# Four attention layers on one core: the planner gets a second table of priorities, for single steps, and a look-ahead rule

## The chip, the cores and the metric

The kernel runs on one core of a Trainium2 chip. The metric is the device time in microseconds (us) of one execution. The kernel before took 495.99 us, the median of 3 runs (495.36 to 499.28). Its five compute queues are PE (matmuls), DVE and ACT (vector and scalar work), POOL and SP. SP does no arithmetic here: it issues the DMA transfers.

## The reference

`x` is 2 batches of 512 rows of 128 numbers, the context 2 batches of 77 rows. Four layers follow each other:

```
x = L0(x, ctx)   # two quantised attentions (self "a1", cross "a2"), then a gated GELU MLP ("ff0")
x = L1(x, ctx)   # cross attention "l1", 16 heads, residual, layer norm
x = L2(x, ctx)   # causal self attention "sa", cross attention "ca", ReLU MLP "ff2", a layer norm after each
x = L3(x, ctx)   # causal cross attention "l3", 8 heads, residual, layer norm
```

A float attention computes `softmax(q k^T * scale) v` per head in full float precision. For a self attention each of 4 query tiles of 128 rows meets up to 512 keys, for a cross attention 77.

## The kernel before, in words

**Work.** The two batches (b = 0 and 1) run as two staggered streams on one core, so that one stream's layer covers the waits of the other's. The program first describes everything as *steps*: a tuple such as `("rows", "sa", 0, 1, 3, 0)` with an engine, an estimated cost, the steps that must come before it, and the PSUM place that it takes or gives back. There are 652 steps on PE, 571 on DVE, 328 on ACT, 186 on POOL and 53 on SP.

**A float attention layer** of one batch goes like this. `turn` (PE, L998) and `take` (ACT) transpose the rows; `project` and `kv` (PE, L1018, L1141, L1144) make q, k and v. q and k are each split into three bf16 parts: `high` (ACT), then `low`, `middle`, `lower` (DVE, L1470, L1482, L1489). `select` (PE, L1170) arranges the parts in PSUM, and `lay` (ACT L1686, DVE L1500) copies them to the tiles that the scores read (BIG for q, KS for k). Heads go in groups of four, `i` = 0 to 3. For each group `rows` (PE, L1197, in the self attention with a mask matmul L1201) computes scores, and `row_max` (DVE, L1536, L1532, for the cross attentions L1539) takes their maxima; `shift` (DVE, L1552, L1554), `shift_turn` (PE, L1213), `shift_take` (ACT, L1695) and `shift_stack` (a DMA from SP) bring the maxima back as rows of an operand. Only then can `tile` (PE, L1229) compute the shifted scores, `tile_exp` (ACT, L1723) their exponentials, `sum` (PE, L1248) the product with v, `group` (ACT), `return` (PE, L1260) and `divided` (DVE) the finished heads. `turn`, `take`, `out` (PE, L1098) and `add` (DVE, L1447) project them back; a layer norm is `stats` (DVE, L1303 to L1315), `root` (POOL, L1763), `center` (DVE, L1335) and `final` (DVE, L1353).

**The gated MLP of layer 0** is `chunk` (PE, L1112, L1114), `gelu` (ACT), `gated` (DVE, L1456), `mlp_out` (PE, L1127). In the quantised attention a unit's last steps are `round` (POOL, L1804), `ptrans` (PE, L1065), `pttake` (DVE, L1428) and `pv` (PE, L1087).

**What sets the order.** `Plan.schedule` places the steps one by one on a modelled clock. Among all open steps it takes the one that can start first; where two could start at the same time the more urgent one wins. Urgency is the length of the longest path of steps that hangs on a step, plus two entries of the table `BONUS`: one for its kind, layer and batch, one for its group, layer and batch. The result is one fixed list of steps per engine, and each engine then works strictly through its list, waiting on semaphores. Where the model sees PE idle for 0.7 or more, `fill_gaps` puts matmuls of nothing into a free PSUM place (L981, "fillers" below; nobody reads them).

**PSUM.** Scores, selects and tiles need one of three pairs of banks (PAIR), small results a single bank (MBb or half of a pair), `sum` the bank PVb. A step that takes a place waits until its last reader is done.

## Time and profile before

| | |
|---|---|
| runs | 495.99 us median, 495.36 to 499.28 |
| the profiled execution | 496.4 us, of which 494.6 us are its span |
| PE busy | 420.7 us (85%), 4220 instructions |
| DVE busy | 388.4 us (79%) |
| ACT busy | 335.6 us (68%) |
| POOL busy | 182.0 us (37%), nearly all before 210 us |
| mean granted clock of TensorE | 0.986 |

A `busy` sum counts an engine's own work only. The quantised attentions end at about 208 us; what follows are the float layers. In a timeline row the numbers are the start, the duration, the engine, the line and operation, and in square brackets how long the engine sat idle before it and what ended that. The granted clock is a share of full speed: 1.00 is 2.4 GHz, 0.50 is 1.2 GHz.

### The profile page before, as it was taken

How to read it: one execution, taken by the hardware profiler on the slowest of the kernel's cores; microseconds unless marked ns; L12 is line 12 of the kernel's file. 1: busy time of each engine (PE TensorE's matmuls, PEld its weight loads, DVE VectorE, ACT ScalarE, POOL GpSimd, SP SyncE). 2: the span in 40 equal slices, each digit the busy share in tenths (PEclk: the TensorE clock that was granted, in tenths of full speed). 3: DMA queues.
4: the chain of work that ended last, by engine and by line, in shares of the span. 5: the costliest groups of instructions: out<-in, count | busy, mean ns of one | idle time of the engine just before them, and what ended most of it. 6: DMA issues, size and time to landing. Idle time of an engine off the chain costs nothing.

```text
span 494.6 us, 11867 instructions
## 1 busy us (share of the span) xinstructions
PE 420.7 (85%) x4220; PEld 264.5 (53%) x4242; DVE 388.4 (79%) x894; ACT 335.6 (68%) x852; POOL 182.0 (37%) x337
## 2 busy tenths in 40 slices
PE   5977777777778777989999989999999999998893
PEld 4655444554546645564654445656665545575551
DVE  6899999999998768555556899768873786697747
ACT  1797998978899999524777704784758577813371
POOL 7288888788888788610000000000000000121101
PEclk9999998999999999999999999999999999999987
DMA  6809401000000000000000000000000000000001
GB/s 231 341 16 271 127 1 58 2 2 2 1 2 3 1 3 3 1 1 1 3 2 4 2 0 3 3 1 1 3 3 2 2 3 3 3 1 0 4 3 42
DMA packets 6834, 14.29 MB, mean 29 GB/s; under 512 B 1956, under 2 KB 5108, under 8 KB 6260
## 3 DMA queue, kind: packets, MB, share of 16 engines
q1 hardware_dynamic: 6776, 13.54, 8.6%
q8 instruction: 34, 0.56, 0.5%
q14 instruction: 24, 0.20, 0.1%
HBM read 12.50 MB, written 0.52 MB: 26 GB/s over the span
## 4 chain that ended last, share of the span: by engine, by line
PE 33%; DVE 13%; issue 5%; ACT 5%; POOL 4%; POOLq 0%; DVEq 0%; ACTq 0%
PE PVb L1248 7%; PE PAIR L1229 5%; DVE NM L1536 4%; PE PAIR L1170 4%; PE PAIR L1197 3%; POOL SCRATCH L1804 2%; DVE NM L1539 2%; PE MBb L1260 2%; PE MBb L1127 1%; ACT SCRATCH L1723 1%; POOL RS L1763 1%; PE PAIR L1114 1%; ACT EB L1723 1%; ACT BIG L1686 1%; DVE X L1447 1%
## 5 line engine op out<-in xcount | busy, mean ns | idle before, releaser
L1804 POOL TENSOR_SCALAR SCRATCH<-EB,RW 128x512 f16<-128x512 f32 (+1 forms) x224 | 124.1, 554 | 18.1 <-POOL RW L1791 0.2
L1646 ACT ACTIVATE EB<-PAIR,NM 128x512 f32<-128x512 f32 (+1 forms) x256 | 126.4, 509 | 4.2 <-issue 1.0
L1763 POOL TENSOR_TENSOR RS<-VE,HALF 128x4 f32<-128x4 f32 x16 | 18.7, 1169 | 261.9 <-DVE VE L1313 137.2
L1393 DVE TENSOR_REDUCE MX<-PAIR 128x2 f32<-128x1024 f32 x64 | 77.7, 1216 | 2.6 <-PE PAIR L1044 1.8
L1065 PE MATMUL PAIR<-IDH,SCRATCH 128*128 128x128 f16 (+1 forms) x640 | 48.6, 221 | 15.4 <-POOL SCRATCH L1804 9.0
L1428 DVE TENSOR_SCALAR SCRATCH<-PAIR 128x1024 bf16<-128x1024 f16 (+1 forms) x80 | 54.0, 680 | 4.5 <-PE PAIR L1065 4.4
L1646 ACT ACTIVATION_READ_ACCUMULATOR EB<-PAIR,NM 128x1 f32 x256 | 52.7, 206 | 0.0
L1065 PEld LDWEIGHTS PAIR<-IDH,SCRATCH 128*128 128x128 f16 (+1 forms) x640 | 37.9, 102 | 25.8 <-POOL SCRATCH L1804 19.8
L1229 PE MATMUL PAIR<-BIG,KS 116*77 116x512 bf16 (+4 forms) x180 | 49.0, 353 | 2.5 <-ACT EB L1723 0.7
L1197 PE MATMUL PAIR<-KS,BIG 112*128 112x77 bf16 (+4 forms) x420 | 42.8, 231 | 6.4 <-DVE NM L1536 1.5
L1536 DVE TENSOR_REDUCE NM<-PAIR 128x2 f32<-128x1024 f32 (+2 forms) x44 | 41.1, 976 | 8.7 <-PE PAIR L1201 8.6
L1044 PE MATMUL PAIR<-BIG,SCRATCH 128*128 128x512 bf16 x106 | 38.7, 392 | 9.7 <-ACT EB L1646 7.3
L1723 ACT ACTIVATE EB<-PAIR 77x1024 f32<-77x1024 f32 (+3 forms) x44 | 38.0, 908 | 12.1 <-PE PAIR L1232 9.8
L1686 ACT CAST BIG<-PAIR 112x1024 bf16<-112x1024 f32 x24 | 23.8, 1015 | 27.6 <-PE PAIR L1170 27.5
L1723 ACT ACTIVATE SCRATCH<-PAIR 77x1024 f32<-77x1024 f32 (+3 forms) x43 | 37.5, 914 | 5.8 <-PE PAIR L1232 3.4
L1539 DVE TENSOR_REDUCE NM<-PAIR 128x8 f32<-128x616 f32 x40 | 30.4, 795 | 12.9 <-PE PAIR L1197 12.8
L981 PE MATMUL PAIR<-MASK,IDB 128*128 128x256 bf16 x245 | 34.5, 286 | 4.9 <-DMA MASK<-in_masks_c 4.9
L1170 PE MATMUL PAIR<-PARTS,BIG 32*112 32x512 bf16 (+1 forms) x384 | 34.5, 324 | 2.5 <-DVE BIG L1500 1.2
L1197 PEld LDWEIGHTS PAIR<-KS,BIG 112*128 112x128 bf16 x420 | 24.2, 100 | 22.1 <-DVE NM L1536 5.3
L1729 ACT COPY OP<-PVb 128x512 f32<-128x512 f32 x28 | 16.3, 583 | 26.6 <-PE PVb L1248 26.5
L1634 ACT ACTIVATE NM<-MX,QSc 128x2 f32<-128x2 f32 (+1 forms) x80 | 24.2, 302 | 12.8 <-DVE MX L1393 11.8
L1084 PE MATMUL PVb<-SCRATCH 128*128 128x8 bf16 x512 | 22.2, 167 | 10.8 <-DVE SCRATCH L1428 10.6
(156 smaller groups left out, 824.2 us busy)
## 6 DMA issues: line engine op xcount, KB each, us to landing
BIG<-in_zeros_c SPq DMA_DIRECT2D x1, 2048.0 KB, 11.5
V<-in_v_c SPq DMA_DIRECT2D x1, 2048.0 KB
BIG<-in_zeros_c SPq DMA_DIRECT2D x1, 1792.0 KB, 6.8
Rrows<-in_rows SPq DMA_DIRECT2D x1, 1024.0 KB, 16.2
W<-in_weights SPq DMA_DIRECT2D x1, 960.0 KB
BIG<-in_selectors SPq DMA_DIRECT2D x1, 672.0 KB, 3.8
SCRATCH<-in_zeros_c SPq DMA_DIRECT2D x1, 616.0 KB, 12.5
X<-in_x SPq DMA_DIRECT2D x2, 256.0 KB, 3.2
```

Of the source, the lines that this page charges most:

```text
L1044: ins = pe.matmul(pair_of(("scores", g))[:, i, :], q, KBD[:, b, heads[i], :], start=True, stop=True)
L1065: last = pe.transpose(th[0:L.key_rows, m * P:(m + 1) * P], PQ[:, g % NR, i, j * width:(j + 1) * width], IDH[:, :])
L1170: last = pe.matmul(banks[0:SHIFT_ROW, m, at:at + n], selector(L, w, slot, part)[rows], PARTS[rows, i, part, 0:n], start=(part == 0), stop= ...
L1197: last = pe.matmul(out, QS[0:SHIFT_ROW, b, column_of(L, h), t * P:(t + 1) * P], KS[0:SHIFT_ROW, b, h, 0:n], start=True, stop=not masked)
L1229: last = pe.matmul(out, KS[0:r, b, h, k * P:k * P + kn], QS[0:r, b, column_of(L, h), lo:SEQ], start=True, stop=not L.causal)
L1393: ins = dve.tensor_reduce(MX[:, g % NR, 0:2], banks[:, :, :], AX_X, ALU.max)
L1428: dve.tensor_scalar(PT[0:kn, g % 2, :], half_of(("ptrans", g))[0:kn].bitcast(F16), ROUND_HALF + 255.0, ROUND_HALF, ALU.min, ALU.subtract). ...
L1536: ins = dve.tensor_reduce(NM[:, b, i % 2, heads, c], src[:, :, 0:(c + 1) * P], AX_X, ALU.max, negate=True)
L1539: ins = dve.tensor_reduce(NM[:, b, i % 2, heads, :], pair_of(key)[:, :, 0:QT * CTX].rearrange("p m (t c) -> p m t c", t=QT), AX_X, ALU.max ...
L1646: ins = act.activation(E[:, r, bank, at:at + L.keys], banks[:, bank, at:at + L.keys], ACT.Exp, bias=NM0[:, r, i:i + 1], scale=Scalar.scale ...
L1723: act.activation(dst, src, ACT.Exp, scale=L.scale).then_inc(*tile_exp_ready.tick((name, b, i, k, p)))
L1804: ins = pool.tensor_scalar(PQ[:, r, bank, at:at + L.keys], E[:, r, bank, at:at + L.keys], RW[:, r, i:i + 1], ROUND_HALF, ALU.mult, ALU.add)
```

## The change

The program computes the same instructions. `BONUS` gets other numbers for the float layers, with magnitudes up to 3120 where the largest was 1498. A second table, `STEP_BONUS`, has numbers for 116 single steps. And a rule is added: when the next step in time belongs to an engine named in `LOOKAHEAD`, and the modelled clock has reached 185, the most urgent of that engine's steps which could start within the given time is taken, even if another is ready first. It names only SP, with 0.6.

```
+STEP_BONUS = {
+    ('chunk', 'ff0', 1, 0): 2906, ('chunk', 'ff0', 1, 1): 2924, ('chunk', 'ff0', 1, 2): 2215,
...
+    ('row_max', 'sa', 0, 1, 1, 0): 662, ('row_max', 'sa', 0, 1, 1, 1): 671, ('row_max', 'sa', 0, 1, 2, 1): 5,
...
+}
+LOOKAHEAD_FROM, LOOKAHEAD = 185.0, {'SP': 0.6}
...
+        urgency = {k: (u - STEP_BONUS.get(k, 0.0), i) for k, (u, i) in urgency.items()}
         self.start, self.end = {}, {}
...
-            best = None
+            found = []
...
-                rank = (when + switch, urgency[key])
-                if best is None or rank < best[0]:
-                    best = rank, key, when + switch + s["cost"], place
-            _, key, end, place = best
+                found.append((when + switch, urgency[key], key, place))
+            when, _, key, place = min(found, key=lambda f: f[:2])
             s = steps[key]
+            ahead = LOOKAHEAD.get(s["engine"], 0.0) if when >= LOOKAHEAD_FROM else 0.0
+            if ahead:
+                near = [f for f in found if steps[f[2]]["engine"] == s["engine"] and f[0] < when + ahead]
+                when, _, key, place = min(near, key=lambda f: f[1])
+                s = steps[key]
+            end = when + s["cost"]
```

**What moves.** Every engine has the same steps as before. Up to the end of the quantised attentions the lists agree, but for a few filler counts. From there 343 of the 652 PE steps stand at another position, 221 of 571 on DVE, 177 of 328 on ACT, none on POOL. On SP four neighbouring pairs of `shift_stack` transfers change places. The fillers in the float part go from 119 to 84: 65 become 17 up to the end of the cross attention `ca`, and 54 become 67 after it. In the changed kernel the line numbers of `build` are higher by 60.

**The first place** is PE at the change from layer 0 to layer 1. Here L1127 (L1187 after) is `mlp_out` of batch 0, L1065 (L1125) `ptrans`, L1170 (L1230) the selects of q, six matmuls each, and L1112 (L1172) the first chunk of batch 1. Before:

```order
L1065 MATMUL PAIR<-IDH,SCRATCH 77x128 x8
L1127 MATMUL MBb<-W,OP 128x128 x16
L1087 MATMUL PVb<-SCRATCH 128x8 x16
L998 MATMUL PAIR<-IDF,X 128x128 x4
L998 MATMUL PAIR<-IDF,N 128x128 x4
L1018 MATMUL MBb<-HT,W 128x512
L1098 MATMUL PAIR<-W,HT 128x128 x4
L981 MATMUL PAIR<-MASK,IDB 128x256 x30
L1170 MATMUL PAIR<-PARTS,BIG 112x512 x12
L998 MATMUL PAIR<-IDF,N 128x128 x4
L1170 MATMUL PAIR<-PARTS,BIG 112x512 x6
```

and after the change:

```order
L1187 MATMUL MBb<-W,OP 128x128 x16
L1147 MATMUL PVb<-SCRATCH 128x8 x8
L1125 MATMUL PAIR<-IDH,SCRATCH 77x128 x8
L1147 MATMUL PVb<-SCRATCH 128x8 x8
L1058 MATMUL PAIR<-IDF,X 128x128 x4
L1147 MATMUL PVb<-SCRATCH 128x8 x8
L1078 MATMUL MBb<-HT,W 128x512
L1058 MATMUL PAIR<-IDF,N 128x128 x4
L1041 MATMUL PAIR<-MASK,IDB 128x256 x5
L1158 MATMUL PAIR<-W,HT 128x128 x4
L1041 MATMUL PAIR<-MASK,IDB 128x256 x4
L1230 MATMUL PAIR<-PARTS,BIG 112x512 x24
```

`mlp_out` has moved ahead of the last transposes, all four selects stand together, and of 30 fillers before them 9 are left.

**The same place on DVE.** L1470, L1482 and L1489 split q of batch 0; L1447 is `add` of batch 1, L1303 to L1315 its `stats`. Before:

```order
L1470 SCALAR_TENSOR_TENSOR REM<-MBb,C,PARTS 128x512
L1447 TENSOR_TENSOR X<-X,PAIR 128x512
L1482 CAST PARTS<-REM 128x512
L1303 BN_STATS ST<-X 128x6 x4
L1307 BN_AGGR MV<-ST 128x2 x4
L1315 TENSOR_SCALAR VE<-MV 128x4
L1489 TENSOR_TENSOR PARTS<-REM,PARTS 128x512
```

and after:

```order
L1530 SCALAR_TENSOR_TENSOR REM<-MBb,C,PARTS 128x512
L1542 CAST PARTS<-REM 128x512
L1549 TENSOR_TENSOR PARTS<-REM,PARTS 128x512
L1507 TENSOR_TENSOR X<-X,PAIR 128x512
L1363 BN_STATS ST<-X 128x6 x4
```

The three split steps now stand together, ahead of the other batch's `add` and `stats`.

**The second place** is DVE at the entry to the self attention `sa` of batch 0. KS casts are `lay` of k (two for each step), NM reductions `row_max`, and the first SP pair closes group 0. Before:

```order
L1500 CAST KS<-PAIR 64x2x512
L1500 CAST KS<-PAIR 48x2x512
L1500 CAST KS<-PAIR 64x2x512
L1500 CAST KS<-PAIR 48x2x512
L1536 TENSOR_REDUCE NM<-PAIR 128x2 x5
L1532 TENSOR_REDUCE NM<-PAIR 128x4
L1536 TENSOR_REDUCE NM<-PAIR 128x2 x4
L1552 CAST SP<-NM 128x2x2x4
L1554 TENSOR_TENSOR SP<-NM,SP 128x2x2x4
```

and after:

```order
L1560 CAST KS<-PAIR 64x2x512
L1560 CAST KS<-PAIR 48x2x512
L1622 RECIPROCAL RD<-MBb 128x16
L1627 TENSOR_TENSOR N<-MBb,RD 128x4x32
L1596 TENSOR_REDUCE NM<-MBb 128x2
L1596 TENSOR_REDUCE NM<-PAIR 128x2 x3
L1592 TENSOR_REDUCE NM<-MBb 128x4
...
L1612 CAST SP<-NM 128x2x2x4
L1614 TENSOR_TENSOR SP<-NM,SP 128x2x2x4
L1596 TENSOR_REDUCE NM<-PAIR 128x2 x3
```

The second `lay` of k (for groups 2 and 3) has moved behind 14 row maxima. On PE, in the same way, the selects of that half of k and `out` of layer 1 stood ahead of the first `rows`, and now follow the rows of two groups; and the first `tile` of group 0 stood behind 20 `rows` steps (all of groups 0 and 1, seven each, and six of groups 2 and 3), and now stands behind 14.

## Rows read from the trace of the kernel before

**Rows 1.** The page's first part: span, and PE's busy time.
```profile
span 494.6 us, 11867 instructions
PE 420.7 (85%) x4220; PEld 264.5 (53%) x4242; DVE 388.4 (79%) x894; ACT 335.6 (68%) x852; POOL 182.0 (37%) x337
```
**Rows 2.** Busy us by stretch: PE, PEld, DVE, ACT, POOL; granted clock, DMA share, GB/s.
```profile
205.70:226.00 20.30, 17.53 (x194) 13.71 (x193) 11.65 (x27) 4.78 (x7) 4.28 (x7) 1.00 0.01 2
226.00:280.00 54.00, 51.91 (x407) 28.16 (x408) 33.15 (x82) 38.43 (x51) 1.02 (x1) 1.00 0.01 2
280.00:301.00 21.00, 18.08 (x147) 10.16 (x145) 20.81 (x27) 4.92 (x6) 0.00 (x0) 1.00 0.01 2
301.00:350.00 49.00, 47.42 (x481) 28.63 (x482) 38.03 (x74) 33.37 (x49) 1.01 (x1) 1.00 0.01 2
350.00:386.00 36.00, 34.48 (x354) 21.22 (x358) 22.45 (x49) 25.14 (x39) 1.04 (x1) 1.00 0.01 3
386.00:432.00 46.00, 42.51 (x451) 24.07 (x444) 34.09 (x107) 33.34 (x49) 3.14 (x3) 1.00 0.01 3
432.00:494.60 62.60, 49.64 (x411) 31.57 (x409) 46.04 (x143) 22.05 (x29) 8.56 (x7) 0.92 0.03 10
```
**Rows 3.** The same, fillers (L981) alone: PE, PEld; clock, DMA share, GB/s.
```profile
205.70:226.00 20.30, 3.93 (x33) 3.17 (x33) 1.00 0.01 2
280.00:301.00 21.00, 3.22 (x22) 1.90 (x22) 1.00 0.01 2
432.00:494.60 62.60, 7.22 (x54) 5.00 (x54) 0.92 0.03 10
```
**Rows 4.** Timeline of PE at the change from layer 0 to layer 1.
```profile
207.67 0.64 PE L1065 MATMUL PAIR<-IDH,SCRATCH 128*77 128x128 f16 x8 [0.19 <-POOL SCRATCH L1804]
208.15 3.79 PE L1127 MATMUL MBb<-W,OP 128*128 128x128 f32 x32
...
215.97 3.44 PE L981 MATMUL PAIR<-MASK,IDB 128*128 128x256 bf16 x30
219.34 1.58 PE L1170 MATMUL PAIR<-PARTS,BIG 32*112 32x512 bf16 x12
...
226.02 1.10 PE L1112 MATMUL PAIR<-HT,W 128*128 128x512 f32 x2 [0.23 <-DVE NM L1539]
```
**Rows 5.** Timeline of DVE at the same place.
```profile
216.01 0.75 DVE L1470 SCALAR_TENSOR_TENSOR REM<-MBb,C,PARTS 128x512 f32<-128x512 f32 x1 [2.48 <-ACT PARTS L1676]
216.67 0.68 DVE L1447 TENSOR_TENSOR X<-X,PAIR 128x512 f32<-128x512 f32 x1
217.38 0.43 DVE L1482 CAST PARTS<-REM 128x512 bf16<-128x512 f32 x1
...
219.12 0.68 DVE L1489 TENSOR_TENSOR PARTS<-REM,PARTS 128x512 bf16<-128x512 f32 x1
```
**Rows 6.** Timeline of DVE at the entry to the self attention.
```profile
279.74 4.95 DVE L1500 CAST KS<-PAIR 64x1024 bf16<-64x1024 f32 x4 [0.55 <-PE PAIR L1170]
284.72 5.21 DVE L1536 TENSOR_REDUCE NM<-PAIR 128x2 f32<-128x1024 f32 x5
...
293.64 0.19 DVE L1552 CAST SP<-NM 128x16 bf16<-128x16 f32 x1
```
**Rows 7.** Timeline of PE: the first tile of the self attention.
```profile
301.03 0.38 PE L1229 MATMUL PAIR<-BIG,KS 116*128 116x512 bf16 x1 [0.23 <-DVE NM L1536]
```
**Rows 8.** All roots on POOL (ns min/median/max), then the longest, and DVE after it.
```profile
L1763 POOL TENSOR_TENSOR RS<-VE,HALF x16: 1007/1024/2966, 8.0 to 489.8; 128x4 f32<-128x4 f32 x16
...
456.29 2.97 POOL L1763 TENSOR_TENSOR RS<-VE,HALF 128x4 f32<-128x4 f32 x1 [10.72 <-DVE VE L1313]
...
458.31 0.79 DVE L1539 TENSOR_REDUCE NM<-PAIR 128x8 f32<-128x616 f32 x1
```
**Rows 9.** Stretches of 4 us around the one fall of the clock late in the kernel.
```profile
466.00:470.00 4.00, 3.21 (x45) 1.87 (x44) 1.87 (x3) 2.50 (x3) 0.00 (x0) 1.00 0.02 5
470.00:474.00 4.00, 3.61 (x33) 2.74 (x31) 2.18 (x5) 2.66 (x4) 0.00 (x0) 0.59 0.02 4
```

More of the change, by code:

```diff
@@ L158 @@
     ('', 'a1', 0): -28, ('', 'a1', 1): -13, ('', 'a1_o', 0): -123, ('', 'a1_o', 1): 49, ('', 'a2', 0): -63,
-    ('', 'a2', 1): -17, ('', 'a2_o', 0): 54, ('', 'a2_o', 1): 14, ('', 'ca', 0): -654, ('', 'ca', 1): 838,
-    ('', 'ca_o', 0): -17, ('', 'ca_o', 1): -5, ('', 'ca_x', 0): 259, ('', 'ca_x', 1): 36, ('', 'ff0', 0): 26,
[5 rows of a table removed]
-    ('', 'sa_o', 1): -50, ('', 'sa_x', 0): 9, ('', 'sa_x', 1): 680, (0, 'ca', 0): -17, (0, 'ca', 1): 190,
[73 rows of a table removed]
-    ('take', 'a2_o', 0): 12, ('take', 'a2_o', 1): 12, ('take', 'ca_o', 0): 5, ('take', 'ca_o', 1): 113,
@@ L241 @@
-    ('take', 'ca_x', 0): 181, ('take', 'ca_x', 1): 122, ('take', 'ff2_x', 1): -24, ('take', 'l1_o', 0): 101,
-    ('take', 'l1_o', 1): 36, ('take', 'l1_x', 0): 100, ('take', 'l1_x', 1): 48, ('take', 'l3_x', 0): 21,
-    ('take', 'l3_x', 1): -20, ('take', 'ln1', 0): -76, ('take', 'ln1', 1): -77, ('take', 'ln2', 0): 71,
-    ('take', 'ln2', 1): 142, ('take', 'ln3', 0): -104, ('take', 'ln3', 1): -63, ('take', 'sa_o', 0): 100,
-    ('take', 'sa_x', 0): 12, ('take', 'sa_x', 1): -14, ('tile', 'ca', 0): 14, ('tile', 'ca', 1): 442,
[3 rows of a table removed]
@@ L249 @@
-    ('turn', 'a1_o', 1): -52, ('turn', 'a2_o', 0): -66, ('turn', 'ca_o', 0): -36, ('turn', 'ca_o', 1): -8,
-    ('turn', 'ca_x', 0): 313, ('turn', 'ca_x', 1): 25, ('turn', 'ff2_x', 0): -52, ('turn', 'ff2_x', 1): 19,
[3 rows of a table removed]
-    ('turn', 'sa_o', 0): 24, ('turn', 'sa_o', 1): 4, ('turn', 'sa_x', 0): -9, ('turn', 'sa_x', 1): 373,
-    ('values', 'ca', 0): 281, ('values', 'ca', 1): 102, ('values', 'l1', 0): 261, ('values', 'l1', 1): 30,
-    ('values', 'l3', 0): -134, ('values', 'l3', 1): -33, ('values', 'sa', 0): -10, ('values', 'sa', 1): -58,
-}
+    ('', 'a2', 1): -17, ('', 'a2_o', 0): -600, ('', 'a2_o', 1): 786, ('', 'ca', 0): -1319, ('', 'ca', 1): 1258,
@@ new lines @@
+    ('', 'ca_o', 0): 2859, ('', 'ca_o', 1): 336, ('', 'ca_x', 0): 532, ('', 'ca_x', 1): -831, ('', 'ff0', 0): 462,
[5 rows of a table added]
+    ('', 'sa', 0): -1433, ('', 'sa', 1): -754, ('', 'sa_o', 0): -1101, ('', 'sa_o', 1): -1011, ('', 'sa_x', 0): -130,
[84 rows of a table added]
+    ('take', 'ca_o', 0): 507, ('take', 'ca_o', 1): -1388, ('take', 'ca_x', 0): 1339, ('take', 'ca_x', 1): 98,
[3 rows of a table added]
+    ('take', 'ln3', 0): -481, ('take', 'ln3', 1): 245, ('take', 'sa_o', 0): -122, ('take', 'sa_o', 1): -433,
+    ('take', 'sa_x', 0): 930, ('take', 'sa_x', 1): -1584, ('tile', 'ca', 0): 1223, ('tile', 'ca', 1): 1112,
[4 rows of a table added]
@@ new lines @@
+    ('turn', 'a1_o', 1): -52, ('turn', 'a2_o', 0): 407, ('turn', 'a2_o', 1): 66, ('turn', 'ca_o', 0): 66,
+    ('turn', 'ca_o', 1): 1210, ('turn', 'ca_x', 0): 1624, ('turn', 'ca_x', 1): 336, ('turn', 'ff2_x', 0): -929,
[3 rows of a table added]
+    ('turn', 'ln3', 1): -903, ('turn', 'sa_o', 0): -215, ('turn', 'sa_o', 1): -763, ('turn', 'sa_x', 0): 264,
+    ('turn', 'sa_x', 1): -186, ('values', 'ca', 0): 56, ('values', 'ca', 1): 71, ('values', 'l1', 0): 261,
+    ('values', 'l1', 1): 30, ('values', 'l3', 0): 591, ('values', 'l3', 1): 1025, ('values', 'sa', 0): 236,
@@ L260 @@
+    ('values', 'sa', 1): 535,
+}
+STEP_BONUS = {
+    ('chunk', 'ff0', 1, 0): 2906, ('chunk', 'ff0', 1, 1): 2924, ('chunk', 'ff0', 1, 2): 2215,
+    ('chunk', 'ff0', 1, 3): 1963, ('final', 'l1', 1): -1600, ('gated', 'ff0', 1, 3): 544, ('kv', 'l3', 1): -1483,
+    ('out', 'sa', 1): 2992, ('ptrans', 77): -5, ('ptrans', 79): -222, ('return', 'ca', 1, 2): -2126,
[34 rows of a table added]
+    ('turn', 'sa_x', 0): 393, ('values', 'sa', 0): -1065,
+}
+LOOKAHEAD_FROM, LOOKAHEAD = 185.0, {'SP': 0.6}
 class Plan:
```

214 rows, old and new, of tables (BONUS, STEP_BONUS) are left out of this document.

## The prediction, on record before the changed kernel ran

> **What bounds the kernel now.** I read the page's busy shares first: PE is busy 420.7 of 494.6 us, more than any other engine [rows 1]. That is a mean over stages, and the change touches only the float part, so next I cut that part into stretches [rows 2]. From 226 to 432 us PE is busy 92% and more in every stretch but one, at full clock. The float layers up to the end of `ca` are thus bound by the amount of PE work, and the order can only win there what PE does *not* work. That is idle time plus fillers [rows 3], since a filler is a wait with matmuls of nothing in it. Stretch by stretch (length less busy, plus fillers where the rows have them):
>
> - 205.7 to 226 us, layer 0 to layer 1: 2.77 idle + 3.93 fillers = 6.7 us of 20.3.
> - 280 to 301 us, entry to the self attention: 2.92 + 3.22 = 6.1 us of 21. DVE is busy 20.81 of the 21, ACT only 4.92: here DVE is the bound.
> - the four other stretches from 226 to 432 us: idle 2.1 + 1.6 + 1.5 + 3.5 = 8.7 us of 185.
> - 432 to 494.6 us, the tail: 13.0 idle + 7.2 fillers = 20.2 us of 62.6. It is a chain of dependent steps of the last batch (MLP, layer 3, last norm, store), not an amount of work.
>
> The first two hold 12.8 us of waiting in 41 us. The last look, at the timelines, asks who causes them [rows 4 to 7].
>
> **The change, part by part.**
>
> *A. Layer 0 to layer 1.* PE issues 30 fillers for 3.44 us and then the selects of q at 219.34 [rows 4]. Their last operand, `lower`, is written by DVE at 219.12 + 0.68 = 219.80, though `low` began at 216.01: the `add` and `stats` of the other batch stand between [rows 5]. In the new order the three steps follow each other: 216.01 + 0.75 + 0.43 + 0.68 = 217.9, which is 1.9 us earlier. The second term is `mlp_out`. It starts at 208.15 behind a transpose (0.64 us) that itself had to wait for POOL [rows 4]; now it stands ahead of both, with three fillers (0.11 us each, from 3.44/30) before it, so it starts about 0.9 us earlier, and everything behind it (`add`, transpose, projection, `high`, `low`) moves along. Sum 2.8 us. Removing the whole wait would give 6.7, and nothing comes if the other batch's chain (stats, root, scale, first chunk at 226.02) is what counts. But that chain does not lose either: its `stats` come 0.43 + 0.68 = 1.1 us later behind the split steps and 0.9 us earlier through `mlp_out`, and of the work that PE did between its transpose and its first chunk, a select and four `rows` steps, only two `rows` steps are left there. I take **-3.0 us**, ends 0 and -6.7.
>
> *B. Entry to the self attention.* DVE lays all of k in 4.95 us, and its first row maximum starts at 284.72. Ten maxima later, at 293.64, `shift` of group 0 follows, and the first tile runs at 301.03 [rows 6, 7]. Half of these casts, 2.5 us, now stand behind the maxima of two groups, and on PE two selects (1.58 us for two in rows 4) and one `out` leave the place ahead of the first rows. So the first maximum comes at least 2.5 us earlier, up to 4. `shift` then is due near 290, and the tile follows it at once on PE where it stood behind six more `rows` steps, each of which waits for a DVE maximum of about 1 us (5.21/5). The first tile should thus run some 7 us earlier, and ACT, idle for 16 of 21 us, gets its exponentials while DVE is still at the maxima. DVE's own sum is unchanged, so the gain is what PE and ACT now do beside it: all 6.1 us at best; nothing if DVE stays the bound also after 301 us, where it is busy 38 of 49. That last is far from full, so I take three quarters: **-4.5 us**.
>
> *C. The rest up to 432 us.* 8.7 us idle in 185 [rows 2]. The order differs in nearly every place, and the planner has 65 fillers before and 17 now in this whole part, which says only where it expects gaps. I take -1.0, ends +3 and -3.
>
> *D. The tail.* The same steps in nearly the same order. One swap counts: `center` now directly follows `stats` of the last norm before layer 3, and the `lay` and a row maximum (0.79 us) that stood ahead of `final` change place with it. There the root took 2.97 us beside the cast, where the median of 16 is 1.02 [rows 8]. If it becomes short, `final` comes about 0.9 us earlier. Against that stand 13 more fillers, 1.5 us. I take 0, ends -0.9 and +1.5.
>
> *Edits that cost nothing.* POOL's list is unchanged. The look-ahead moves four pairs of small DMAs on SP, each pair along with the groups whose tiles are now in that order; SP has nothing else to do there, DMA share 0.01 [rows 2]. Without that cover one transfer would wait for its neighbour, some tenths of a us.
>
> *New waits.* The engines keep strictly to their lists, and every deviation of real durations from the planned ones costs. The stretches that are now full of work have 8.7 idle in 185, 4.7%. The 41 us of A and B, once filled, should have as much: 1.9 us, of which A's and B's terms, taken short of their ends, hold a part. I add **+1.5 us**.
>
> Sum: -3.0 - 4.5 - 1.0 + 0 + 1.5 = -7.0 us. The profiled execution took 496.4 us in all (span 494.6), so 489.4; the median of the runs is 0.4 lower. Forecast **489.0 us**, -1.4%.
>
> *Row against rule.* In all stretches up to 432 us the clock was granted in full, 2.4 GHz, the one with 33 fillers included [rows 2]. The Trainium skill ("TensorE: Matmul & The Clock Gate", section "What's actually happening") says that the throttled state is the default and that activity releases it, which speaks against an order that drops 48 of 65 fillers. By the trace these stretches keep their clock; by the rule some could lose it, and that is the third rival.
>
> **The rivals.**
>
> 1. *DVE keeps the self attention.* The earlier tiles only bring PE sooner to a point where it waits for later maxima, and B is given back but for 0.5, as is C. For: DVE 20.81 of 21 us. Against: 38 of 49 and 22 of 36 in the next stretches [rows 2]. 496.4 - 3.0 - 0.5 + 1.5 - 0.4 = 494.0; with half of B, 492.2. I put it at 492.5.
>
> 2. *Slower: the batches block each other in the self attention.* The new PE list runs all eight selects of batch 1 and many of its `rows` between tiles of batch 0. Each select holds a bank pair until its `lay` is done (on DVE 2.5 us for a k half), and tiles need the same pairs. If PE waits there as it did from 280 to 301 us, 6.1 in 21, for half of the 85 us from 301 to 386, that is 12.3 us where now some 1.6 are idle in such a half: +10.7, and 496.4 + 10.7 - 3.0 - 4.5 + 1.5 - 0.4 = 500.7. Slower at all begins when this mechanism costs more than the 7.0 of the sum. Against: in the same stretches DVE and ACT have 24 and 26 us free.
>
> 3. *The clock falls in the body.* In the tail it did: 4 us at a mean of 0.59 after a stretch with PE busy 3.21 of 4 [rows 9]. 0.59 means 0.82 of the 4 us at 1.2 GHz, so 1.6 us of PE work lost. Two or three such spells in a part bound by PE work give 489.0 + 3.2 to 4.8: 493.
>
> 4. *More than forecast.* A and B in full but for the 1.5, C at -3, D at -0.9: 496.4 - 6.7 - 6.1 - 3 - 0.9 + 1.5 - 0.4 = 480.8; with A half way, about 483.
>
> 5. *The order does not matter,* as the waits only move: 495 to 496. Against: the two large waits have causes in the lists themselves, a foreign `add` and `stats`, and a `lay` that nothing needed yet.
>
> **How the numbers follow.** 1% is 5 us, so "faster" means below 491.0 and slower above 501; about so much can a measurement of this kernel tell from no change. Chances: forecast 0.56 (own range 486 to 491.5, 0.51 of it below 491.0), rival 1 0.16 (0.03 of it below 491), rival 2 0.07, rival 3 0.05, rival 4 0.11, rival 5 0.05. Faster 0.51 + 0.03 + 0.11 = 0.65, slower 0.05 of rival 2, rounded up to 0.07 for stalls that I did not see; same 0.28. The range 484.0 to 494.5 takes in the forecast, rivals 1 and 3 and a part of 4; outside stay rival 2, 5 and the low half of 4, a little under 0.2.
>
> **What would show it.** A: the four selects at about 216.5 us in one block, the first chunk of batch 1 near 223 instead of 226.02, fillers of that place about 1 us. B: first row maximum of `sa` 2.5 to 4 us earlier relative to the lay of q, first tile about 10 us behind it instead of 16, PE's idle time and fillers in those 21 us below 2.5. C: idle shares of 3 to 5% as now. D: from `turn` of the last batch's `ca` output to the end, 61 us as now. The prediction is wrong if PE's idle time between 290 and 390 us grows by more than it shrank before, if the clock shows stretches below 1.00 before 432 us, or if the tail is longer.

## The result: 484.0 us, and the profile after

The changed kernel took 483.97 us, the median of 4 runs (483.12 to 484.86). The kernel before, run beside it, took 496.47 (495.36 to 499.28). The ratio is 0.974 with a 95% interval of 0.9695 to 0.9785. The forecast was 489.0, with a range from 484.0 to 494.5. The direction was right, but the gain, 12.5 us, was nearly twice the 7.0 of the sum, and the time lies at the lower edge of the range, just outside it. The profiled execution took 483.7 us, of which 481.9 are its span.

The page of the changed kernel, first part, answers to [rows 1]:

```profile
span 481.9 us, 11805 instructions
PE 415.3 (86%) x4187; PEld 265.0 (55%) x4209; DVE 389.0 (81%) x894; ACT 335.6 (70%) x852; POOL 180.4 (37%) x337
```

PE's busy sum fell by 5.4 us. Of that, 4.7 us are fillers: the groups of their line sum up to 52.7 us before (378 matmuls) and 48.0 now (345). The number of other matmuls is the same (3842), and DVE's and ACT's sums hardly differ. So nearly all of the 12.7 us by which the span is shorter came out of waiting.

Where they came out is read best between landmarks that both kernels have. I take the starts of `add` on DVE (L1447, after L1507): `add a2 0`, which lies ahead of every moved step, then `add ff0 1`, `add l1 0`, `add l1 1`, `add sa 1`, `add ca 1` and the end of the span. The kernel before, busy us by stretch, columns as in [rows 2]:

```profile
190.31:239.08 48.77, 43.66 (x355) 29.23 (x353) 27.31 (x72) 26.47 (x78) 17.32 (x40) 1.00 0.01 2
239.08:260.69 21.61, 20.69 (x215) 11.68 (x213) 14.69 (x34) 14.64 (x20) 0.00 (x0) 1.00 0.01 2
260.69:296.03 35.34, 31.93 (x237) 15.86 (x234) 29.44 (x58) 20.00 (x25) 1.02 (x1) 1.00 0.01 2
296.03:392.74 96.71, 92.26 (x959) 57.02 (x959) 70.46 (x146) 61.06 (x92) 2.05 (x2) 1.00 0.01 2
392.74:436.87 44.13, 41.33 (x390) 22.26 (x388) 33.10 (x99) 31.95 (x46) 3.29 (x3) 1.00 0.01 3
436.87:494.60 57.73, 44.77 (x390) 28.78 (x390) 41.96 (x133) 21.47 (x28) 8.41 (x6) 0.91 0.04 11
```

Its fillers (L981) alone, where they changed most, columns as in [rows 3]:

```profile
190.31:239.08 48.77, 6.95 (x57) 5.12 (x54) 1.00 0.01 2
260.69:296.03 35.34, 2.40 (x16) 1.35 (x16) 1.00 0.01 2
296.03:392.74 96.71, 1.42 (x10) 0.89 (x10) 1.00 0.01 2
```

The same stretches of the changed kernel, and then its fillers (L1041) alone:

```profile
189.53:237.75 48.22, 43.35 (x363) 29.62 (x362) 31.09 (x80) 26.28 (x79) 16.78 (x40) 0.96 0.01 2
237.75:257.34 19.59, 19.19 (x185) 10.88 (x184) 12.86 (x29) 14.72 (x21) 0.00 (x0) 1.00 0.01 3
257.34:288.25 30.91, 27.80 (x210) 14.95 (x210) 25.19 (x52) 18.10 (x24) 1.05 (x1) 1.00 0.01 2
288.25:385.45 97.20, 95.28 (x1019) 60.49 (x1016) 78.12 (x159) 65.92 (x97) 3.03 (x2) 0.98 0.01 2
385.45:424.75 39.30, 37.29 (x322) 19.87 (x321) 27.94 (x88) 29.30 (x42) 3.36 (x3) 1.00 0.01 3
424.75:481.90 57.15, 44.57 (x403) 27.99 (x401) 42.56 (x135) 21.38 (x28) 7.62 (x6) 0.95 0.04 11
```

```profile
189.53:237.75 48.22, 4.89 (x36) 3.11 (x34) 0.96 0.01 2
257.34:288.25 30.91, 0.71 (x5) 0.49 (x5) 1.00 0.01 2
288.25:385.45 97.20, 0.00 (x0) 0.00 (x0) 0.98 0.01 2
```

The first number behind a stretch is its length. Before less after: 0.78 ahead of the change, then 0.55, 2.02, 4.43, -0.49, 4.83 and 0.58, sum 12.7. The fourth stretch, both batches' self attention, did not get shorter. It got fuller: PE works 95.28 of 97.20 us without one filler, where it had worked 92.26 less 1.42 of fillers. That is 4.4 us more, of which 1.2 us are the same work done at a lower clock (the experiments on the clock below have the profile without that). Counted in matmuls without fillers, 70 more run in this stretch (1019 instead of 949) and 68 fewer in the next (322 instead of 390), and that is where the length shows. **A stretch can earn its gain in one place and pay it out in the next.**

Place A on PE, answering to [rows 4]: the selects (L1230) stand at 216.03 instead of 219.34, three in a block and the fourth behind a wait for a bank pair that ACT must free.

```profile
216.03 1.55 PE L1230 MATMUL PAIR<-PARTS,BIG 32*112 32x512 bf16 x18
218.63 0.85 PE L1230 MATMUL PAIR<-PARTS,BIG 32*112 32x512 bf16 x6 [1.06 <-ACT BIG L1746]
219.59 1.10 PE L1257 MATMUL PAIR<-KS,BIG 112*128 112x77 bf16 x16
220.50 1.11 PE L1058 MATMUL MBb<-IDF,N 128*128 128x128 f32 x4
221.41 1.25 PE L1257 MATMUL PAIR<-KS,BIG 112*128 112x77 bf16 x16
222.49 1.44 PE L1172 MATMUL PAIR<-HT,W 128*128 128x512 f32 x2
```

The timeline of DVE at the entry to the self attention, answering to [rows 6], and that of PE at the first tile, answering to [rows 7]:

```profile
271.03 1.23 DVE L1560 CAST BIG<-PAIR 112x1024 bf16<-112x1024 f32 x1
273.27 2.46 DVE L1560 CAST KS<-PAIR 64x1024 bf16<-64x1024 f32 x2 [0.52 <-PE PAIR L1230]
277.21 0.69 DVE L1596 TENSOR_REDUCE NM<-MBb 128x2 f32<-128x512 f32 x1 [0.87 <-PE MBb L1261]
...
284.80 0.19 DVE L1612 CAST SP<-NM 128x16 bf16<-128x16 f32 x1
```

```profile
289.30 0.23 PE L1289 MATMUL MBb<-BIG,KS 116*128 116x128 bf16 x1
```

Half of k is laid (2.46 us instead of 4.95), ten maxima follow, `shift` comes at 284.80 instead of 293.64, the first tile 11.7 us earlier. Counted from `add a2 0` in each profile, `shift` is 8.1 us earlier and the tile 10.95.

### The profile page after: what moved, and what is told of

It reads as the page before. It is cut to its first block, busy times and chain, and to the rows that moved or that the text cites. A ratio compares the mean times of both kernels' runs of the same rounds, so it can differ in the third digit from the quotient of the medians.

```text
span 481.9 us, 11805 instructions
## 1 busy us (share of the span) xinstructions
PE 415.3 (86%) x4187; PEld 265.0 (55%) x4209; DVE 389.0 (81%) x894; ACT 335.6 (70%) x852; POOL 180.4 (37%) x337
## 4 chain that ended last, share of the span: by engine, by line
PE 44%; DVE 21%; ACT 13%; issue 12%; POOL 8%; DMA 1%; POOLq 0%; DVEq 0%; ACTq 0%
PE PVb L1308 7%; ACT EB L1706 6%; POOL SCRATCH L1864 6%; DVE MX L1453 5%; PE PAIR L1289 5%; PE PAIR L1257 5%; PE PAIR L1230 4%; DVE SCRATCH L1488 3%; PE PAIR L1174 2%; DVE NM L1599 2%; PE PAIR L1125 2%; PE PAIR L1172 2%; PE MBb L1187 2%; DVE NM L1596 2%; ACT SCRATCH L1783 2%
## 5 line engine op out<-in xcount | busy, mean ns | idle before, releaser
L1864 POOL TENSOR_SCALAR SCRATCH<-EB,RW 128x512 f16<-128x512 f32 (+1 forms) x224 | 122.7, 548 | 18.1 <-POOL RW L1851 0.2
L1125 PE MATMUL PAIR<-IDH,SCRATCH 128*128 128x128 f16 (+1 forms) x640 | 49.6, 224 | 12.6 <-POOL SCRATCH L1864 6.3
L1125 PEld LDWEIGHTS PAIR<-IDH,SCRATCH 128*128 128x128 f16 (+1 forms) x640 | 38.9, 104 | 22.6 <-POOL SCRATCH L1864 16.6
L1289 PE MATMUL PAIR<-BIG,KS 116*77 116x512 bf16 (+4 forms) x178 | 47.1, 348 | 3.8 <-ACT EB L1783 1.3
L1257 PE MATMUL PAIR<-KS,BIG 112*128 112x77 bf16 (+4 forms) x412 | 41.8, 233 | 2.3 <-DVE NM L1596 0.8
L1596 DVE TENSOR_REDUCE NM<-PAIR 128x2 f32<-128x1024 f32 (+2 forms) x40 | 39.0, 1007 | 4.4 <-PE PAIR L1261 3.8
L1783 ACT ACTIVATE SCRATCH<-PAIR 77x1024 f32<-77x1024 f32 (+3 forms) x42 | 36.4, 924 | 6.0 <-PE PAIR L1292 3.3
L1041 PE MATMUL PAIR<-MASK,IDB 128*128 128x256 bf16 x239 | 33.5, 282 | 4.9 <-DMA MASK<-in_masks_c 4.9
L1230 PE MATMUL PAIR<-PARTS,BIG 32*112 32x512 bf16 (+1 forms) x384 | 34.6, 329 | 3.2 <-ACT BIG L1746 1.2
L1694 ACT ACTIVATE NM<-MX,QSc 128x2 f32<-128x2 f32 (+1 forms) x80 | 24.1, 301 | 13.0 <-DVE MX L1453 11.7
L1746 ACT CAST BIG<-PAIR 112x1024 bf16<-112x1024 f32 x24 | 23.5, 1018 | 12.8 <-PE PAIR L1230 12.7
L1144 PE MATMUL PVb<-SCRATCH 128*128 128x8 bf16 x512 | 22.3, 168 | 10.8 <-DVE SCRATCH L1488 10.6
L1789 ACT COPY OP<-PVb 128x512 f32<-128x512 f32 x28 | 16.3, 584 | 21.3 <-PE PVb L1308 21.2
## 6 DMA issues: line engine op xcount, KB each, us to landing
BIG<-in_zeros_c SPq DMA_DIRECT2D x1, 2048.0 KB, 12.5
```

What stands on the lines that cost most here:

```text
L1125: last = pe.transpose(th[0:L.key_rows, m * P:(m + 1) * P], PQ[:, g % NR, i, j * width:(j + 1) * width], IDH[:, :])
L1230: last = pe.matmul(banks[0:SHIFT_ROW, m, at:at + n], selector(L, w, slot, part)[rows], PARTS[rows, i, part, 0:n], start=(part == 0), stop= ...
L1257: last = pe.matmul(out, QS[0:SHIFT_ROW, b, column_of(L, h), t * P:(t + 1) * P], KS[0:SHIFT_ROW, b, h, 0:n], start=True, stop=not masked)
L1289: last = pe.matmul(out, KS[0:r, b, h, k * P:k * P + kn], QS[0:r, b, column_of(L, h), lo:SEQ], start=True, stop=not L.causal)
L1596: ins = dve.tensor_reduce(NM[:, b, i % 2, heads, c], src[:, :, 0:(c + 1) * P], AX_X, ALU.max, negate=True)
L1783: act.activation(dst, src, ACT.Exp, scale=L.scale).then_inc(*tile_exp_ready.tick((name, b, i, k, p)))
```

## Experiments

Two theories had to be told apart. **Terms add up**: each place pays for itself, so A, B and C can be had one by one. **The self attention as a whole**: time won at the front is kept only if the lists behind it take it up.

For most kernels the planner was run with the old and with the new tables, and the two sequences were merged. A third pass then places the steps strictly in the merged sequence and puts in fillers anew. Excerpt, as for the first kernel:

```
+            when, _, key, place = min(found, key=(lambda f: self.SEQUENCE[f[2]]) if self.SEQUENCE else (lambda f: f[:2]))
...
+def merged(old, new):
+    first, rest = new, old
+    head = [k for k in sorted(first.start, key=first.start.get) if first.start[k] < 240.0]
+    return {k: n for n, k in enumerate(head + [k for k in sorted(rest.start, key=rest.start.get) if k not in head])}
```

### The ladder: new in front, old behind

**New up to 240** (the excerpt above).

> Every engine's list is the changed kernel's for the steps that its planner places before 240 (the change from layer 0 to layer 1), and the old order for all steps that are left. Two theories. TERMS ADD UP: each place pays for itself, so this keeps what the changed kernel had gained at the first chunk of batch 1 (226.02 to 222.49, of which 0.8 us came before the change's first step): 3 to 3.5 us faster than before, 492.5 to 493.5. SA AS A WHOLE: time won at the front is only kept where the self attention's lists take it up; with the old lists behind it the lead shrinks to 0 to 1 us: 495 to 496.5.

496.74 us, ratio to before 1.0018 (1.0001 to 1.0035). The first place alone, with the old lists behind, gains nothing.

**Old up to 240**, `first, rest = old, new`, cut at 240.4.

> The reverse: old order up to 240 (the stretch from layer 0 to layer 1 as before, with its 30 fillers and the q split behind the other batch's add and stats), then the changed kernel's order. TERMS ADD UP: 3 to 3.5 us slower than the changed kernel, 487 to 487.5, and the clock stays full where it fell at 218 to 226. SA AS A WHOLE: the place matters little, 484 to 485.5.

489.78 us, ratio 0.9874 (0.9844 to 0.9904): 5.8 us slower than the changed kernel, more than either theory said. The same place is thus worth nothing with the old lists behind it and nearly 6 us with the new ones.

The traces say where this is lost: right behind the joint, from `add ff0 1` to `add l1 0`, well ahead of the self attention. The new front with old lists behind it, and then the old front with new ones:

```profile
238.71:261.90 23.19, 22.42 (x210) 12.88 (x208) 11.23 (x25) 14.61 (x20) 0.00 (x0) 1.00 0.01 2
```

```profile
240.08:264.31 24.23, 22.63 (x227) 12.81 (x225) 16.41 (x37) 14.96 (x21) 0.00 (x0) 1.00 0.01 2
```

The two kernels that they are made of took 21.61 (before) and 19.59 us (changed). From `add a2 0` to `add l1 0` it is 70.38 before and 67.81 changed, but 71.86 and 73.07 in the two joined kernels. Behind `add l1 0` each has the lengths of the kernel whose lists it follows, to 0.02 us up to `add ca 1`, but for one fall of the clock. So a joined list costs something of its own at the joint: of the 5.8 us, only some 2.6 are the difference between the old and the new front (70.38 less 67.81), and 2.7 are the joint (73.07 less 70.38). The second theory is right that the lists behind decide, but for the front these are the lists of the next 22 us and not those of the self attention.

**New up to 293**, the first tile of the self attention.

> The changed order up to the first tile of the self attention (early row maxima, late second half of k's lay), the old order behind it. TERMS ADD UP: the front's 3 to 3.5 and the entry's 3.5 (idle plus fillers of 6.1 became 2.65): 6.5 to 7 us faster than before, 489 to 489.5. SA AS A WHOLE: the old lists behind cannot use the early tile, since batch 1's steps stand where they stood; no better than the front alone, 492 to 496.5, and PE's idle time behind the first tile grows by what was saved ahead of it.

497.30 us, ratio 1.0031 (1.0017 to 1.0044). At `add l1 1` it leads the kernel before by 6.6 us (99.14 us behind `add a2 0` instead of 105.72), and at `add sa 0` it is 2.0 behind (180.37 and 178.40). Its stretch from `add l1 1` to `add sa 0`, its fillers in it (L1041), and the timelines of PE and of DVE just behind the first tile:

```profile
290.40:371.63 81.23, 76.78 (x771) 48.53 (x770) 59.91 (x107) 47.86 (x70) 1.01 (x1) 1.00 0.01 2
```

```profile
290.40:371.63 81.23, 7.41 (x59) 5.51 (x59) 1.00 0.01 2
```

```profile
292.66 2.67 PE L1041 MATMUL PVb<-MASK,IDB 128*128 128x256 bf16 x23
295.93 0.38 PE L1257 MATMUL PAIR<-KS,BIG 112*128 112x512 bf16 x1 [0.60 <-issue]
```

```profile
293.37 2.46 DVE L1560 CAST KS<-PAIR 64x1024 bf16<-64x1024 f32 x2
```

The new entry postpones the second half of k's `lay`, and the old list asks for it at once: the next `rows` belong to group 2, PE fills 23 times and starts them at 295.93, just behind the cast's end at 293.37 + 2.46 = 295.83. The new list has all seven tiles of group 0 at that point. The stretch took 81.23 us, of which 11.86 are idle or fillers; before, `add l1 1` to `add sa 0` took 72.68, of which 4.07. This too is a cost of the joint.

**New up to 351**, with batch 1's selects and part of its row scores between batch 0's tiles.

> The changed order up to 351, that is with the selects and row maxima of batch 1 pulled in between the tiles of batch 0, then the old order. TERMS ADD UP: the front, the entry and a half of the later self attention, 8 to 9 us faster than before: 487 to 488. SA AS A WHOLE: the step from the kernel that follows the new order only to the first tile to this one is the largest of all, 5 us or more, and this one is within 5 us of the changed kernel.

491.74 us, ratio 0.9917 (0.9891 to 0.9943). This is 5.6 us better than the kernel above, as the second theory had it (5 or more), but still 7.8 above the changed kernel, where that theory allowed 5.

**New up to 388**, both self attentions.

> The changed order up to 388, that is to the end of both batches' self attention, then the old order. From `add sa 1` to `add ca 1` the changed kernel took 39.3 us where the one before and all kernels with an old self attention took 44.1. CARRIED: these 4.8 us are work of batch 0's `ca` that had already been done beside batch 1's self attention, because batch 0 left it 18 us earlier; the order inside `ca` matters little, the stretch stays under 41.5 and the time within 2.5 us of the changed kernel (484.5 to 486.5). CA ORDER: the new order inside `ca` itself gives them; then the stretch goes back to 44 and the time to 488 to 489.

486.45 us, ratio 0.9796 (0.9747 to 0.9846). 10.8 us under the kernel before that ran beside it. Against the kernel above it is 5.3 us by the times and 7 by the distances to the kernels before, which ran on different chips. So it is not shown which of the last two steps is the larger one. The stretch from `add sa 1` to `add ca 1`, and its fillers (L1041):

```profile
386.25:427.93 41.68, 38.89 (x342) 21.19 (x342) 28.55 (x90) 29.33 (x42) 3.32 (x3) 1.00 0.01 3
```

```profile
386.25:427.93 41.68, 2.31 (x18) 1.60 (x18) 1.00 0.01 3
```

44.13 before, 41.68 here, 39.30 in the changed kernel: half of the 4.8 us comes with the order of the self attention, the other half only with the order inside `ca`. PE's work without fillers is already down from 41.33 to 36.58 us here, since it was done beside the self attention. But 5.1 of the 41.68 us are idle or fillers, where the changed kernel has 2.0: the old order of `ca` turns half of what was carried into waits.

So the ladder reads +1.2, +1.7, -3.8, -10.8 and, for the whole change, -12.5 us. Measured from the front, all of the gain sits in the lists of the self and cross attention; measured from the back, the front is worth about 6. Neither is a price of a place, as each kernel of the ladder also pays for its joint. The ladder shows that parts of the two lists do not fit together; it cannot show what a place is worth inside the changed list. The runs that undo one thing there come closer to that.

### Single mechanisms, undone in the changed kernel

**`add` and `stats` between the split steps** (the larger half of A).

```
+    at.update({k: (at['middle', 'q', 'l1', 0][0], 0) for k in (('add', 'a2', 1),)} | {('stats', 'ln3', 1): (at['lower', 'q', 'l1', 0][0], 0)})
```

> The changed kernel with one thing put back at its first place: on DVE the other batch's `add` stands again between `low` and `middle` of q, and its `stats` between `middle` and `lower`; everything else follows the changed order. This sizes the larger half of term A. AS PREDICTED: the selects of q come 1.9 us later (216.03 to about 218), the other batch's `add` a little earlier, and since PE is full of work behind it the whole moves along: 1.5 to 2.5 us slower than the changed kernel, 485.5 to 486.5. ABSORBED: PE finds rows and chunks of the other batch meanwhile; under 0.7 us.

484.67 us, ratio 0.9759 (0.9714 to 0.9803), 5 runs from 484.60 to 488.59, the slowest of them the profiled one. There the selects came 29.00 us behind `add a2 0` instead of 26.50, and `add a2 0` to `add ff0 1` took 49.43 us where the changed kernel took 48.22 with a fall of the clock and 47.6 without one (below). The planner put 26 fillers ahead of the late selects. By the traces the place costs 1.2 us, or 1.8 against profiles without a fall of the clock, as this one has none there; the whole times do not separate that from nothing.

**All of k laid first** (B undone).

```
+    at.update({k: (at['row_max', 'sa', 0, 0, 3, 0][0], 0) for k in at if k[:4] == ('lay', 'k', 'sa', 0)} | {k: (at['rows', 'sa', 0, 0, 1, 1][0], 0) for k in at if k[:4] == ('select', 'k', 'sa', 0)})
```

> The changed kernel with the entry to batch 0's self attention put back: all four selects of k and both `lay` of k ahead of the row scores and, but for one, of the row maxima; everything else follows the changed order. This sizes term B in place. AS PREDICTED: the first row maximum but one 2.5 to 4 us later, the first tile at 293 to 296 instead of 289.30, and 4 to 5.5 us slower than the changed kernel, 488 to 489.5. TERM TOO SMALL: the delay runs through the full list of the self attention and grows: 6 us or more slower, 490 and above. NOT CARRIED: as in the ladder, where the new entry alone gave nothing, it is caught up by `add sa 0`: under 2 us slower.

489.00 us, ratio 0.9853 (0.9806 to 0.99): 5.0 slower than the changed kernel. `add l1 0` to `add l1 1`, where the changed kernel took 30.91, and PE at the first tile:

```profile
257.51:293.20 35.69, 31.91 (x247) 17.48 (x246) 27.64 (x54) 20.12 (x26) 1.05 (x1) 1.00 0.01 2
```

```profile
294.03 0.22 PE L1289 MATMUL MBb<-BIG,KS 116*128 116x128 bf16 x1
```

4.44 us of the 35.69 are fillers, where the changed kernel has 0.71. All 4.8 us are lost at the entry and stay lost: the next stretch took 61.41 us, the changed kernel's 61.40. Inside the changed list, term B was sized well.

**Batch 1's selects and row scores 4 us later.**

```
+    batch1 = lambda k: k[0] == "rows" and k[1:3] == ("sa", 1) or k[0] == "select" and k[2:4] == ("sa", 1)
+    at = {k: t + 4 * batch1(k) for k, t in new.start.items()}
+    return {k: n for n, k in enumerate(sorted(at, key=at.get))}
```

> The changed kernel's order, in which only the selects and `rows` of the self attention of batch 1 are put 4 us later in the list (what depends on them follows as it becomes ready). INTERLEAVING PAYS: they give PE work while batch 0's tiles wait and feed DVE; without that, waits come back between 310 and 390: 6 us or more slower than the changed kernel, over 490. BLOCKING (the slower rival of the prediction): they hold bank pairs that batch 0's tiles need, so putting them off helps batch 0 and costs little: `add sa 0` earlier than 349.65, the time 482 to 486.

505.17 us, ratio 1.0165 (1.0117 to 1.0212): 21 us slower than the changed kernel. Its stretch to `add sa 0`, and the fillers in it:

```profile
290.56:364.28 73.72, 69.98 (x671) 43.96 (x670) 52.89 (x89) 41.51 (x58) 1.01 (x1) 1.00 0.01 2
```

```profile
290.56:364.28 73.72, 10.44 (x79) 7.22 (x79) 1.00 0.01 2
```

Batch 0 does not get through sooner when batch 1's steps get out of its way: `add sa 0` comes 172.95 us behind `add a2 0` instead of 160.12, and 14.2 us of the 73.7 are waits. What the run cannot tell is how much of this is the missing cover and how much is a strict list whose other steps were not placed anew.

**No look-ahead rule**, `LOOKAHEAD = {}`.

> The changed kernel's tables without the look-ahead rule for SP. AS PREDICTED (the rule only swaps neighbouring pairs of small transfers): no difference over 1 us, 483 to 485. FEEDBACK: which transfer is placed first changes when its tiles become ready in the planner, and with it every later choice, so the numbers of the tables fit no more: 279 PE steps stand elsewhere and the fillers of the float part grow; slower than the changed kernel by 5 us or more.

506.01 us, ratio 1.0181 (1.0134 to 1.0229). I had costed this edit at nothing, because in the final lists it swaps four neighbouring pairs of small transfers. But the planner applies the rule while it builds the lists, and the tables were chosen with it in place. Without it 279 PE steps stand elsewhere, and the kernel is 22 us slower than the changed one, and 8.8 slower than the one before.

### The clock

**Fillers beside the selects of layer 1.**

```
+PLAN.fill.update({('select', 'q', 'l1', 0, 1, 1): ('PV', 9), ('rows', 'l1', 0, 1, 0, 0): ('PV', 2)})
```

> The changed kernel with 11 more fillers beside the four selects of q of batch 0 in layer 1: 9 ahead of the fourth (where PE is idle 1.06 us) and 2 behind it. There the clock fell to 0.50 at 220 to 222 and `rows` x16 took 1.10 and 1.25 us. CLOCK BY IDLE TIME: with the gap filled the clock stays up and the rows take 0.73: 0.7 to 1.3 us faster than the changed kernel. CLOCK BY THE SELECTS: the fall follows the sparse selects themselves (32 rows of the array, as at 318 to 322, where PE is idle for only 0.34), so it comes all the same; no gain, or 0.2 slower.

483.21 us, ratio 0.9725 (0.9678 to 0.9772). PE at the place of the first timeline above:

```profile
218.18 1.16 PE L1041 MATMUL PVb<-MASK,IDB 128*128 128x256 bf16 x9
219.30 0.85 PE L1230 MATMUL PAIR<-PARTS,BIG 32*112 32x512 bf16 x6
220.09 0.39 PE L1041 MATMUL PVb<-MASK,IDB 128*128 128x256 bf16 x2
220.32 0.73 PE L1257 MATMUL PAIR<-KS,BIG 112*128 112x77 bf16 x16
221.18 0.66 PE L1058 MATMUL MBb<-IDF,N 128*128 128x128 f32 x4
221.67 0.72 PE L1257 MATMUL PAIR<-KS,BIG 112*128 112x77 bf16 x16
```

`rows` x16 are back at 0.73 instead of 1.10 and 1.25, and from `add a2 0` to `add ff0 1` the kernel took 47.55 us. Of all kernels whose lists equal the changed one's up to there, seven profiles show the fall and 48.22 to 48.78 us, two show none and 47.56 and 47.60. With the fillers two profiles show none, 47.49 and 47.55. The fall thus costs 1.0 us and comes by chance; no profile with fillers had it. What the fillers do is not told apart: they fill the 1.06 us in which PE stood idle ahead of the fourth select, and they also stand among the selects. The two profiles without a fall had the same list and no fillers, so the gap alone does not bring the fall each time.

**The changed kernel again, and fillers at both places.** For the second place:

```
+ ('select','k','sa',1,0,1): ('PV', 2), ('select','q','sa',1,1,0): ('PV', 2), ('select','k','sa',1,0,0): ('PV', 2),
+ ('select','k','sa',1,1,1): ('PV', 3), ('select','k','sa',1,1,0): ('PV', 4)
```

> The changed kernel itself, as the base for the other three on one chip: 483.5 to 485. If the clock falls at one of the two places by chance, its single runs spread over 2 to 3 us, and the profile shows 0 to 2 falls between 216 and 326.

> The changed kernel with 11 fillers at the selects of q of layer 1 and 13 more in the middle of batch 1's eight selects of the self attention. There PE has little idle time (0.34 us), so up to 1.4 us of fillers (13 x 0.107) are paid out of PE's own time, if nothing else waits there. CLOCK CAN BE BOUGHT: the falls go at both places (0.7 us each by the stretches with and without a fall): 0.7 to 1.4 us faster than the changed kernel run beside it, and its runs spread less. NOT WORTH IT: the first place gives 0.7, the second costs what it gives: 0.3 to 0.8 faster.

484.85 us for the changed kernel (6 runs, 482.43 to 486.07; ratio 0.9767, 0.9735 to 0.9799) and 484.29 with the fillers (483.66 to 485.06; 0.976, 0.9733 to 0.9787). The same list from `add l1 1` to `add sa 0` in three profiles: the changed kernel again, the changed kernel, and the one with `add` between the split steps.

```profile
289.78:350.46 60.68, 59.13 (x599) 37.59 (x596) 55.17 (x92) 41.16 (x57) 1.01 (x1) 1.00 0.01 2
```

```profile
288.25:349.65 61.40, 60.37 (x599) 38.34 (x596) 55.18 (x92) 41.03 (x57) 1.01 (x1) 0.97 0.01 2
```

```profile
291.48:354.46 62.98, 61.95 (x599) 39.37 (x595) 55.27 (x92) 41.16 (x57) 1.01 (x1) 0.95 0.01 2
```

A fall costs 0.7 or 2.3 us here. With 13 fillers in this stretch there was none, and it took 61.89: they cost 1.2, which is more than the smaller fall and less than the larger. No run shows that filling the second place pays.

**A further searched order**, other numbers in `STEP_BONUS`, without and with the 11 fillers of the first place.

> The changed kernel with other numbers in the table for single steps, found by a further search; 166 PE steps stand at another position, from the selects of layer 1 on. MORE CAN BE HAD: the waits of PE (idle and fillers) up to `add ca 1` fall below 17.9 us, the time is 1 to 2.5 us under the changed kernel. FLOOR: 483.5 to 485 as before it, since the lists deviate from the chip by as much as the search finds.

> The same order with the 11 fillers at the selects of q in layer 1. If the clock's fall there is a cost of its own, this is 0.5 to 1 us under the searched order without them; if not, equal to it.

484.58 us (0.9761, 0.9732 to 0.979) and 483.38 us (0.974, 0.9712 to 0.9768). The clock fell at the first place without the fillers (0.96 in that stretch, 48.03 us) and not with them (1.00, 46.85 us), as in the pairs above. With fillers the kernel is 1.5 us under the changed kernel that ran beside it, by medians of 6 runs each, but the intervals overlap. No version was shown to beat the changed kernel.

## Where the prediction was right and where it failed

**A, forecast -3.0 us.** The landmarks that it named came: selects at 216.03 (about 216.5), first chunk of batch 1 at 222.49 (223). Counted from `add a2 0`, that is 2.5 and 2.8 us earlier, and `mlp_out` is 1.2 earlier (0.9). So the mechanism came as described. In length, the stretch up to `add ff0 1` gained only 0.55 us, or 1.2 in the profiles without a fall of the clock (47.6 instead of 48.77). Another 2.02 us came from there to `add l1 0`, which the forecast had under C. Up to `add l1 0` the kernel is thus 2.6 us shorter. How much of that is A is not shown: the larger half of A, undone alone, cost 1.2 to 1.8 us by the traces and nothing that the whole times could tell. Fillers just ahead of the selects went from 3.44 us to 1.31.

**B, forecast -4.5.** -4.43 in its stretch, and 5.0 when undone. The first of these agrees in part by the choice of the landmark: PE's idle time and fillers fell from 5.8 to 3.8 us only (forecast: below 2.5 in its 21 us), while DVE's sum fell from 29.44 to 25.19, since the second `lay` of k now stands behind `add l1 1`. What shows the size is the run with B undone. The first maximum came only 1.1 us earlier relative to the `lay` of q (6.2 us behind it instead of 7.2), not 2.5 to 4: DVE waited 0.52 and 0.87 us for PE between. The rest came from the tile following 12.1 us behind the first maximum instead of 16.3.

**C, forecast -1.0, is the step that failed.** From `add l1 1` to `add ca 1` the kernel is 4.34 us shorter (140.84 to 136.50), and the waits in it fell from 8.7 to 3.9 us, if fillers count as waits. (The 8.7 us of the forecast are another sum that comes out alike: idle time alone, of all four stretches of C.) The same kernel in a profile without the fall took 135.78 us there, with 4.45 of waits. I had listed these waits and took one us of them, since "the order differs in nearly every place" seemed to say nothing. It said that batch 0 could run through its self attention with hardly a pause: `add sa 0` came 19.1 us earlier, batch 1's 7.3 us, and part of batch 0's `ca` then lay beside batch 1's self attention. The end of -3 was too near as well. Which of the moved steps bring these 4.3 us, no run isolates; the landmarks and the counts of matmuls show only where they come.

**New waits, forecast +1.5, did not come.** I took the 4.7% of idle time in the full stretches for a property of strict lists. In the changed kernel it is 1.03 us of 61.40, 0.88 of 35.80 and 2.01 of 39.30 (1.7, 2.5 and 5.1%); without the fall of the clock the first is 1.55 of 60.68 (2.6%). An observed idle share is what the present order leaves, no floor. C and this term together were forecast at +0.5 and gave -4.3; that is 4.8 us, where the forecast was off by 5.0. The other parts nearly cancel. The 0.8 us ahead of the change's first step are in the profile's 12.7, but are chance: `add a2 0` started between 189.53 and 192.30 in the profiles.

**D, forecast 0:** 57.73 to 57.15 us. The root behind `stats` of the last norm before layer 3 took 1.04 us instead of 2.97 [rows 8], and `final` follows it by 2.42 instead of 3.41 us. The 13 more fillers cost 1.8 us of PE time, but no visible length. With the granted clock at 0.91 before and 0.95 after, the 0.58 us may be the clock alone.

**The edit costed at nothing** (the look-ahead) was costed by the pairs that it swaps in the final lists. That is not all that it does: it changes what the planner places afterwards, and the kernel without it is 22 us slower.

**The rivals.** 1, DVE keeps the self attention: no. DVE is busy 55.18 of 61.40 us up to `add sa 0`, where it was 57.17 of 72.68, and PE is still full. 2, the batches block each other: no, the stretch got fuller, and the interleaved steps seem to be the cover, as far as the run with them 4 us later tells. The sum had no term for that. 3, the clock: it did fall in the body, at 220 to 222 and at 319 to 322, to 1.2 GHz, which the prediction had named as a sign of being wrong. PE was busy during both falls; it had stood idle for 1.06 us ahead of the first and for 0.34 ahead of the second. Two falls cost 1.7 us together (1.0 and 0.7, from profiles with and without them), not 3.2 to 4.8, and in the three profiles with 11 fillers the first did not come. The rule of the Trainium skill ("TensorE: Matmul & The Clock Gate", section "What's actually happening") that the throttled state is the default and activity releases it is what I had set against dropping fillers. The traces agree in that the clock stayed at 1.00 there in the profiles with fillers (47.49 and 47.55 us); the last section has rows with PE busy throughout and the clock at 0.50, which the rule alone does not explain. 4, more than forecast (480.8 to about 483): its total came near, and it had C at -3; its A and B in full did not come. 5, the order doesn't matter: false for the whole; the front alone with old lists behind it did give 496.74, but by a loss at the joint.

**A flaw in the form of the sum.** The terms belong to lists that fit together, and a sum has no entry for the fit. A and B with the old lists behind them give +1.7 us, with the new lists -12.5.

**A number that lay at hand.** The kernel's planner has its own modelled clock. Its last step ends (`max(PLAN.end.values())`) at 496.4 with the old tables and at 484.2 with the new, 12.2 us earlier, where 12.5 were measured. For the joined and undone lists it says 498.4, 489.3, 499.1, 491.4, 486.1, 486.6 and 490.1 in the order in which they stand above, all within 2 us of the medians, and for the last two 507.8 and 511.3, which is 2.6 and 5.3 too much. It is no judge of small gains: for the further searched order it says 482.3, and 484.58 were measured. The forecast summed waits by hand and left this number out.

## What to carry to other kernels

- Where an engine works through a fixed list beside others, cost a reordering per stretch between landmarks that both kernels share, and ask of each gained wait whether the next steps in the list can use the time. A postponed step is free only if the steps that move up do not need it.
- In stretches that are nearly full, take the idle time that is left as what can go (here it went down to some 2% in two stretches of three), not as a floor. Where two streams share the bounding engine, look at how far the first one runs ahead: what it leaves early covers the second.
- A table of priorities holds only for the planner it was made with. Judge its parts together, and do not undo one rule of it.
- A list joined from two others pays for its joint. Compare the stretch right behind the joint with both parents before you read the total as the price of a part.
- If the program has a model of its own time, read what it says of the change first, and ask how far it was off on the kernels that you have measured.
